# TensorE's steps in a loop: one place each for q, k, x and turned v, and a new order of products in a step

## The chip, the cores and the metric

The kernel runs on the 8 cores of one Trainium2 chip, as one program with different data. The time is the device time of the slowest core in microseconds (us). The kernel before took 532.09 us, the median of 3 runs (528.67 to 548.88).

## What is computed

x is (4, 192, 192, 64), float32: image, row, column, channel. It is normalised in 32 groups of 2 channels over the whole image, then goes through windowed attention (windows of 8 x 8 pixels, 64 tokens, 8 heads of 64, shifted by 4), and is added to the result.

```python
y = group_norm(x, 32 groups)
y = roll(y, (-4, -4)); windows of 8 x 8 -> x_inp (nw, 64 tokens, 64)
q = x_inp @ Wq * 64 ** -0.5; k, v = split(x_inp @ Wkv)
sim = q @ k.T + pos_emb            # per window and head, 64 x 64
out = softmax(sim) @ v             # 64 x 64 per head
out = out.reshape(nw, 64, 512) @ Wo + bo; roll back
return x + out
```

Each core has half an image: 288 windows. It reads the whole image for the sums of the group norm.

## The kernel before

**Tiles.** A core's windows are cut into 24 steps of 3 tiles (`TILES`), 72 tiles in all (a tile's number is `slot`). A tile holds 4 windows: 2 `w` by 2 sets `st`. All products on 64 x 64 blocks come in fours (`CORNERS`), one for each quarter of the array. Inputs of the projections are split in a high and a low float16 part (`x_hl`, `w_qkv`), three products for each (`PARTS`).

**Products of TensorE.** For a step: 3 projections of v (`project_v`, line 736, 6 products of 512 columns each), projections of q and k (`project_qk`, line 747), and for each tile `scores` (line 782, 64 products of 64 columns), `transposes` of the probabilities (line 796, 8 products of 128 x 128), `weigh` (line 815, 64 products) and, for a step, `output` (line 832, 64 products of 192 columns). q and k are projected for a pair of steps at once: a slice of 64 features takes 12 products of 384 columns, and half of the 16 slices are made in either step of the pair before. v is projected one step ahead.

**The ring.** All products go to 4 pairs of PSUM banks (`ring`, `PAIRS`). `ring_uses` numbers the uses in TensorE's order, and use n has pair n mod 4. `ring_filled` counts what TensorE has filled; `ring_free` of a pair counts what VectorE and ScalarE have read of it. TensorE waits for it before it fills a pair again (`wait_banks`), by a number that grows over the whole run.

**The other engines**, for each tile and half w. VectorE: `add_positions` (line 638), `maxima` (647), `sums` (659), `inverses` (665), and it reads k (623) and finishes the output (678). GpSimd: `below_max` (359, subtracts the row's maximum), `half_sums` (369, folds half w = 1 for the sum), `probabilities` (378) and the low part of x (387). ScalarE: `exps` (501), and it reads q (455), one k slice in four (467), v (479), the transposes (`read_pt`, 511) and the weighed values (`read_o`, 524), and makes the high part of x (438). SP turns v from tokens to head rows by 8 DMAs of 192 KB in a step (`turn_v`, line 307), at most 3 in flight, loads x by pairs of steps, and loads the residual and stores y.

**Order.** Each engine's order is written out by hand in its loop over the steps, and differs from the others'. x, q, k, v_tok, v_sb have two places each, by the parity of the step or pair. Ahead of the loop, `FIRST` projects 3 tiles of v and all 16 slices of q and k of the first pair. Ahead of all stands the group norm's statistics (18 loads of 512 KB, VectorE, up to 43 us).

Of the kernel before, what the change touches and what calls it, by code (L numbers as in the profile page):

```python
# [32 lines left out]
P = 128  # L33
# [16 lines left out]
HALF = HEADS // 2  # L50
SET_TOK = TILES * L
SIDE = WIN * SET_TOK
PAIR_TILES = 2 * TILES
PAIR_TOK = 2 * SET_TOK
PAIR_SIDE = 2 * SIDE
PAIRS = 4
V_FLYING = 3
CORNERS = ((0, 0), (1, 1), (0, 1), (1, 0))
# [3 lines left out]
AHEAD = (("v", 0), ("v", 1), ("q", 0), ("k", 0), ("v", 2), ("q", 1), ("k", 1), ("k", 2), ("q", 2), ("q", 3), ("k", 3))  # L62
SLICES_A_STEP = SLICES // 2


def part_ahead(step, which, steps):

    kind, n = AHEAD[which]
    if kind == "v":
        return (kind, step + 1, n) if step + 1 < steps else None  # L70
    pair = step // 2 + 1
    return (kind, pair, n + SLICES_A_STEP * (step % 2)) if 2 * pair < steps else None

FIRST = tuple((kind, 0, n) for kind, n in AHEAD) + tuple((kind, 0, n + SLICES_A_STEP) for kind, n in AHEAD if kind != "v")


def ring_uses(steps):

    uses = list(FIRST)

    def parts(step, first, last):
        for which in range(first, last):
            use = part_ahead(step, which, steps)
            if use is not None:
                uses.append(use)

    def tile(kind, slot):
        if 0 <= slot < TILES * steps:  # L90
            uses.append((kind, slot))

    for step in range(steps + 1):
        slot = TILES * step
        parts(step, 0, 1)
        tile("s", slot)
        parts(step, 1, 2)
        tile("o", slot - 3)
        parts(step, 2, 3)
        tile("t", slot - 2)  # L100

        parts(step, 3, 4)
        tile("s", slot + 1)
        parts(step, 4, 5)
        tile("o", slot - 2)
        parts(step, 5, 6)
        tile("t", slot - 1)
        parts(step, 6, 8)

        tile("s", slot + 2)  # L110
        tile("o", slot - 1)
        parts(step, 8, 11)
        tile("t", slot)
        if step >= 1:
            uses.append(("out", step - 1))
    fills = itertools.accumulate(2 if use[0] == "t" else 1 for use in uses)
    return {use: number for number, use in enumerate(uses)}, dict(zip(uses, fills))


def build(nc, x_ch, x_pairs, x_out, wq, wkv, wo, bo, pos, out):  # L120
    STEPS = x_out.shape[0]
    PAIRS_OF_STEPS = STEPS // 2
# [9 lines left out]
    use_of, fills_of = ring_uses(STEPS)  # L132

    ctx = ExitStack()
    with ctx:
# [24 lines left out]

        x_in = sb("x_in", [P, XBUF, PAIR_SIDE])

        x_hl = sb("x_hl", [P, 2, 2, PAIR_SIDE], F16)


        q_sb = sb("q_sb", [P, 2, SETS, PAIR_TILES, HEADS, L])
        k_sb = sb("k_sb", [P, 2, SETS, PAIR_TILES, HEADS, L])

        v_tok = sb("v_tok", [P, 2, SLICES, TILES, SETS, DH])
        v_sb = sb("v_sb", [P, 2, HEADS, TILES, SETS, DH])  # L170

        stage_flat = k_sb[:, :, :, :, :, :].rearrange("p a b c h n -> p (a b c h n)")
        stage = [stage_flat[:, i * CHUNK:(i + 1) * CHUNK] for i in range(STAGES)]
        w_f = stage_flat[:, STAGES * CHUNK:STAGES * CHUNK + 3 * INNER]
# [4 lines left out]
        e_sb = sb("e_sb", [P, 2, WIN, HEADS, L])  # L179
        avg = e_sb[:, 1, 1].rearrange("p h j -> p (h j)")[:, 0:P]  # L180
        e_half = sb("e_half", [P, HEADS, L // 2])
        probs = sb("probs", [P, 2, HEADS, WIN, L])
        row_max = sb("row_max", [P, WIN, HEADS])
        row_sum = sb("row_sum", [P, WIN, HEADS])
        row_inv = sb("row_inv", [P, 2, WIN, HEADS])

        pt_sb = sb("pt_sb", [P, HEADS, SETS * L])
# [28 lines left out]
        ring_filled = sem("ring_filled")  # L216
        ring_free = [sem(f"ring_free{i}") for i in range(PAIRS)]
        v_turned = [sem(f"v_turned{i}") for i in range(V_FLYING)]
        max_made = sem("max_made")
        sub_made = sem("sub_made")  # L220
        exp_made = sem("exp_made")
        half_made = sem("half_made")
        sum_made = sem("sum_made")
# [8 lines left out]
        def banks_of(use):  # L232
            return ring[use_of[use] % PAIRS]

        def free_of(use):
            return ring_free[use_of[use] % PAIRS]

        def wait_filled(eng, use, but=0):

            wait(eng, ring_filled, fills_of[use] - but)  # L240

        def wait_banks(eng, use):

            wait(eng, free_of(use), 2 * (use_of[use] // PAIRS))

        def wait_read(eng, use, banks=2):

            wait(eng, free_of(use), 2 * (use_of[use] // PAIRS) + banks)

        def wait_turned(eng, steps):  # L250

            for i, turned in enumerate(v_turned):
                wait(eng, turned, 16 * len(range(i, SLICES * steps, V_FLYING)))

        def of_pair(slot, half):
            return 2 * slot + half + 1
# [7 lines left out]
        def wait_x(eng, steps):  # L264

            wait(eng, x_first_made, min(steps, 2))
            wait(eng, x_made, steps - 2)

        def x_cols(step):

            return slice((step % 2) * SIDE, (step % 2 + 1) * SIDE)
# [14 lines left out]
        def _(sp):  # L286
# [43 lines left out]
            for step in range(STEPS):  # L330
# [4 lines left out]
                if step + 1 < STEPS:  # L335
                    turn_v(step + 1)
# [582 lines left out]
```

## Time and profile before

| | |
|---|---|
| median of 3 runs | 532.09 us (528.67 to 548.88) |
| the profiled execution | 534.58 us |
| its span, first to last instruction | 532.8 us (slowest core; the others 522.6 to 530.8) |
| TensorE busy | 460.4 us, 86% |
| ScalarE busy | 406.3 us, 76% |
| VectorE busy | 387.6 us, 73% |
| GpSimd busy | 364.7 us, 68% |
| granted TensorE clock, mean | 0.993 on cores 0 to 2, 1.000 on the others |
| chain that ended last | TensorE 79%, DMA 5%, "issue" 5% |

The shares are means over a start of 43 us in which only the statistics run, a middle of about 430 us, and an end. So the sections below read the profile by stages. "issue" is time in which an engine waited for nothing that the profile shows. Matmul ends are modelled, so a stretch is measured from start to start.

### The profile page before, as it was taken

Reading aid. Unit: us, or ns where it says so; the run is one execution under the profiler, and the core shown is the slowest. Engines: PE = TensorE matmul, PEld = TensorE weight load, DVE = VectorE, ACT = ScalarE, POOL = GpSimd, SP = SyncE. Lnnn points to the kernel's source line nnn. Section 1 sums busy time; section 2 is a strip of 40 time slices with the busy share of each in tenths; the row PEclk is TensorE's granted clock in tenths of the full one; section 3 lists DMA queues with packets and bytes.
Section 4 is the critical chain, followed back from the end, with each engine's and each line's share of the span. In section 5 each row is a group of like instructions: output and inputs, shape, how many; then the busy total and the mean of one; then the engine's idle time right before and its main releaser. Section 6 shows DMA issues by size and latency. Waiting matters only on the chain.

```text
span 532.8 us, 31733 instructions; the slowest of 8 cores (522.6 to 532.8 us)
## 1 busy us (share of the span) xinstructions
PE 460.4 (86%) x14074; PEld 347.8 (65%) x14074; DVE 387.6 (73%) x767; ACT 406.3 (76%) x846; POOL 364.7 (68%) x389
## 2 busy tenths in 40 slices
PE   0008889999999899999999999999999999999885
PEld 0003557768777577677777777776777777767774
DVE  2785697867967677777977877776786787686761
ACT  0206779888898688888988898898887889778653
POOL 0002288778777768768877777877877877677882
PEclk9999999999999899999999999999999999999989
DMA  8994542453354252353443345245334325325510
GB/s 205 327 308 90 149 121 64 122 153 86 100 151 107 78 151 70 115 153 82 122 133 101 99 138 135 85 119 156 81 100 136 101 73 151 94 62 152 134 37 17
DMA packets 40713, 64.70 MB, mean 121 GB/s; under 512 B 5632, under 2 KB 36352, under 8 KB 40576
## 3 DMA queue, kind: packets, MB, share of 16 engines
q1 hardware_dynamic: 40256, 61.88, 41.4%
q8 instruction: 111, 1.82, 1.5%
q10 hardware_dynamic: 320, 0.79, 0.6%
q14 instruction: 26, 0.21, 0.1%
HBM read 20.19 MB, written 4.72 MB: 47 GB/s over the span
## 4 chain that ended last, share of the span: by engine, by line
PE 79%; DMA 5%; issue 5%; POOL 4%; ACT 3%; DVE 2%; POOLq 0%; SPq 0%; ACTq 0%; DVEq 0%
PE ring L747 18%; PE ring L815 14%; PE ring L796 13%; PE ring L782 13%; PE ring L832 12%; PE ring L736 10%; DMA k_sb<-x_ch 5%; POOL e_in L359 2%; DVE stats L574 1%; POOL probs L378 1%; ACT q_sb L455 1%; ACT v_tok L479 1%; POOL e_half L369 1%; PE ring L719 0%; ACT e_sb L501 0%
## 5 line engine op out<-in xcount | busy, mean ns | idle before, releaser
L359 POOL TENSOR_TENSOR e_in<-s_pos,row_max 128x512 f32<-128x512 f32 x144 | 148.4, 1046 | 43.1 <-DVE row_max L647 40.0
L378 POOL TENSOR_TENSOR probs<-e_sb,row_inv 128x512 f32<-128x512 f32 x144 | 147.4, 1046 | 0.8 <-DVE row_inv L665 0.8
L747 PE MATMUL ring<-x_hl,w_qkv 64*64 64x384 f16 x2304 | 120.3, 327 | 8.5 <-issue 6.9
L638 DVE TENSOR_TENSOR s_pos<-ring,pos_up 128x512 f32<-128x512 f32 x144 | 92.4, 683 | 24.0 <-PE ring L782 23.9
L524 ACT ACTIVATE o_sb<-ring 128x512 f32<-128x512 f32 x144 | 79.1, 609 | 39.2 <-PE ring L815 38.5
L479 ACT ACTIVATE v_tok<-ring 128x512 f32<-128x512 f32 x144 | 78.9, 608 | 26.8 <-PE ring L736 21.2
L501 ACT ACTIVATE e_sb<-e_in 128x512 f32<-128x512 f32 x144 | 92.3, 665 | 8.1 <-POOL e_in L359 8.1
L369 POOL TENSOR_TENSOR e_half<-e_sb 128x256 f32<-128x256 f32 x72 | 52.8, 733 | 65.2 <-ACT e_sb L501 65.0
L815 PEld LDWEIGHTS ring<-pt_sb,v_sb 64*64 64x64 f32 x4608 | 76.6, 135 | 29.6 <-issue 28.0
L815 PE MATMUL ring<-pt_sb,v_sb 64*64 64x64 f32 x4608 | 86.4, 221 | 8.7 <-issue 6.9
L647 DVE TENSOR_REDUCE row_max<-s_pos 128x8 f32<-128x512 f32 x144 | 93.2, 675 | 0.0
L623 DVE COPY k_sb<-ring 128x384 f32<-128x384 f32 x144 | 71.2, 550 | 29.8 <-PE ring L747 29.8
L782 PEld LDWEIGHTS ring<-k_sb,q_sb 64*64 64x64 f32 x4608 | 79.2, 136 | 17.2 <-issue 12.3
L747 PEld LDWEIGHTS ring<-x_hl,w_qkv 64*64 64x64 f16 x2304 | 62.3, 107 | 37.6 <-issue 18.1
L782 PE MATMUL ring<-k_sb,q_sb 64*64 64x64 f32 x4608 | 83.4, 221 | 3.0 <-issue 1.7
L455 ACT ACTIVATE q_sb<-ring 128x384 f32<-128x384 f32 x192 | 82.3, 515 | 4.3 <-PE ring L747 4.3
L796 PE MATMUL ring<-ident,probs 128*128 128x128 f32 x576 | 80.4, 283 | 5.4 <-POOL probs L378 4.3
L511 ACT ACTIVATE pt_sb<-ring 128x512 f32<-128x512 f32 x144 | 81.8, 650 | 2.0 <-PE ring L796 2.0
L796 PEld LDWEIGHTS ring<-ident,probs 128*128 128x128 f32 x576 | 62.7, 143 | 26.5 <-issue 19.9
L832 PE MATMUL ring<-o_sb,w_out 64*64 64x192 f32 x1536 | 68.2, 325 | 1.8 <-ACT o_sb L524 1.2
L832 PEld LDWEIGHTS ring<-o_sb,w_out 64*64 64x64 f32 x1536 | 59.0, 133 | 7.6 <-issue 4.7
L678 DVE SCALAR_TENSOR_TENSOR y_sb<-ring,bo_sb,res 128x192 f32<-128x192 f32 x48 | 17.8, 412 | 62.3 <-PE ring L832 62.3
(39 smaller groups left out, 281.8 us busy)
## 6 DMA issues: line engine op xcount, KB each, us to landing
v_sb<-v_tok SPq DMA_DIRECT2D x192, 192.0 KB
k_sb<-x_ch SPq DMA_DIRECT2D x18, 512.0 KB, 8.8
x_in<-x_pairs SPq DMA_DIRECT2D x12, 384.0 KB, 4.0
res<-x_out SPq DMA_DIRECT2D x24, 192.0 KB, 3.5
out<-y_sb SPq DMA_DIRECT2D x24, 192.0 KB, 3.7
k_sb<-wkv ACTq DMA_DIRECT2D x2, 256.0 KB, 10.7
k_sb<-wq ACTq DMA_DIRECT2D x2, 128.0 KB, 8.9
e_in<-pos SPq DMA_DIRECT2D x2, 128.0 KB, 9.0
```

The source lines that it names most:

```text
L359: pool.tensor_tensor(e_in[:, w], s_pos[:, w], row_max[:, w, :, None].broadcast_to([P, HEADS, L]), ALU.subtract).then_inc(sub_made, 1)
L378: pool.tensor_tensor(probs[:, par, :, w, :], e_sb[:, par, w], row_inv[:, par, w, :, None].broadcast_to([P, HEADS, L]), ALU.mult).then_inc( ...
L455: nc.scalar.activation(head_rows(q_sb, pair, st, s), tokens_of(banks_of(use)[st]), ACT.Copy).then_inc(free_of(use), 1)
L479: nc.scalar.activation(v_tok[:, step % 2, :, tile, st, :], banks_of(use)[st][:, :].rearrange("p (s d) -> p s d", d=DH), ACT.Copy, scale=1. ...
L501: nc.scalar.activation(e_sb[:, slot % 2, w], e_in[:, w], ACT.Exp, scale=1.0 / SIM_UP).then_inc(exp_made, 1)
L638: nc.vector.tensor_tensor(s_pos[:, w].rearrange("p h (t s) -> p h t s", s=SLICES), banks_of(use)[w][:, :].rearrange("p (h s t) -> p h t s" ...
L647: nc.vector.reduce_max(row_max[:, w], s_pos[:, w], AX.X).then_inc(max_made, 1)
L747: last = mm(banks_of(use)[st][w * DH:(w + 1) * DH, 0:PAIR_TOK], w_qkv[r, w_part, col:col + DH], x_hl[r, pair % 2, x_part].rearrange("p (a ...
L782: last = mm(banks_of(use)[w][st * L:(st + 1) * L, h * L:(h + 1) * L], q_sb[r, pair % 2, st, tile, h, :], k_sb[r, pair % 2, st, tile, h, :] ...
L796: last = nc.tensor.transpose(banks_of(use)[half][:, h * P:(h + 1) * P], probs[:, slot % 2, half * HALF + h].rearrange("p w j -> p (w j)"), ...
L815: last = mm(banks_of(use)[w][st * DH:(st + 1) * DH, h * L:(h + 1) * L], v_sb[r, step % 2, h, tile, st, :], pt_sb[r, h, st * L:(st + 1) * L ...
L832: last = mm(banks_of(use)[st][w * C:(w + 1) * C, 0:SET_TOK], w_out[r, s, :], o_sb[r, s, w].rearrange("p a h t -> p (a h t)"), start=s == 0 ...
```

## The change

It takes q, k and x by single steps, so that each step has the same work and the same addresses, and writes TensorE's steps 2 to 22 as one loop that runs 21 times.

- q and k: a use of the ring is now two slices of one step: 24 products of 192 columns, 8 uses in a step, one step ahead. `q_sb`, `k_sb`, `x_hl` and `v_sb` have one place; `v_tok`, `e_sb` and `row_inv` three, `probs` three. The buffers of the statistics no longer lie in `k_sb`.
- Transposes: 16 products of a 64-row half, 64 columns each, one bank for each set, instead of 8 of 128 x 128.
- The ring: a use's pair is given by the table `PLACES`. `ring_free` of a pair is taken down by 2 by TensorE each time (`take_banks`), so that waits are on constants. VectorE frees a score's pair by an instruction of its own behind the maximum (`release_scores`).
- TensorE's order in a step is new: the weighing and the transposes of older tiles come first, the output two steps later instead of one, all of v ahead of q and k.
- One v tile of three is read by VectorE instead of ScalarE; of 8 q/k uses ScalarE reads 5 and VectorE 3. The second sum of the last two tiles of a step comes one tile later.
- SP turns v in two parts, tile 0 (8 DMAs of 64 KB) and tiles 1 and 2 (8 of 128 KB), each when the step before has been weighed.

```diff
-AHEAD = (("v", 0), ("v", 1), ("q", 0), ("k", 0), ("v", 2), ("q", 1), ("k", 1), ("k", 2), ("q", 2), ("q", 3), ("k", 3))
+AHEAD = (("v", 0), ("v", 1), ("v", 2), ("q", 0), ("k", 0), ("k", 1), ("q", 1), ("k", 2), ("q", 2), ("k", 3), ("q", 3))
+PLACES = (0, 2, 3, 1, 3, 0, 2, 3, 1, 0, 2, 3, 1, 0, 2, 3, 1, 0, 2, 3, 1)
...
+            def take_banks(use):
+                if use in taken_over:
+                    pe.wait_ge(free_of(use), 2)
+                    pe.sem_inc(free_of(use), -2)
...
-                kind, pair, s = use
-                col = (INNER if kind == "k" else 0) + s * DH
-                for i, (x_part, w_part) in enumerate(PARTS):
-                    for st, w in CORNERS:
-                        r = slice(st * C, (st + 1) * C)
-                        last = mm(banks_of(use)[st][w * DH:(w + 1) * DH, 0:PAIR_TOK], w_qkv[r, w_part, col:col + DH],
-                                  x_hl[r, pair % 2, x_part].rearrange("p (a w n) -> p w a n", w=WIN, n=L)[:, w],
-                                  start=i == 0, stop=i == len(PARTS) - 1)
+                kind, _, n = use
+                for s in (2 * n, 2 * n + 1):
+                    col = (INNER if kind == "k" else 0) + s * DH
+                    for i, (x_part, w_part) in enumerate(PARTS):
+                        for st, w in CORNERS:
+                            r = slice(st * C, (st + 1) * C)
+                            of_slice = banks_of(use)[st][w * DH:(w + 1) * DH, 0:2 * SET_TOK].rearrange(
+                                "p (a s n) -> p s a n", s=2, n=L)[:, s % 2]
+                            last = mm(of_slice, w_qkv[r, w_part, col:col + DH],
+                                      x_hl[r, x_part].rearrange("p (a w n) -> p w a n", w=WIN, n=L)[:, w],
+                                      start=i == 0, stop=i == len(PARTS) - 1)
...
-                for half in range(2):
-                    for h in range(HALF):
-                        last = nc.tensor.transpose(banks_of(use)[half][:, h * P:(h + 1) * P],
-                                                   probs[:, slot % 2, half * HALF + h].rearrange("p w j -> p (w j)"),
-                                                   ident[:, :])
-                    last.then_inc(ring_filled, 1)
+                for h in range(HEADS):
+                    for st in range(SETS):
+                        r = slice(st * L, (st + 1) * L)
+                        last = nc.tensor.transpose(banks_of(use)[st][:, h * L:(h + 1) * L],
+                                                   probs[r, slot % TILES, h].rearrange("p w j -> p (w j)"), ident[r, r])
+                last.then_inc(ring_filled, 1)
...
-            for step in range(STEPS + 1):
+            def work(step):
                 slot = TILES * step
-                project(part(step, 0))
-                scores(slot)
-                project(part(step, 1))
+                weigh(slot - 4)
+                transposes(slot - 3)
+                scores(slot)
+
+                output(step - 2)
                 weigh(slot - 3)
-                project(part(step, 2))
+                scores(slot + 1)
                 transposes(slot - 2)
+                project(part(step, 0))
+                project(part(step, 1))
 
+                project(part(step, 2))
+                scores(slot + 2)
                 project(part(step, 3))
-                scores(slot + 1)
                 project(part(step, 4))
                 weigh(slot - 2)
                 project(part(step, 5))
                 transposes(slot - 1)
                 project(part(step, 6))
                 project(part(step, 7))
-
-                scores(slot + 2)
-                weigh(slot - 1)
                 project(part(step, 8))
                 project(part(step, 9))
                 project(part(step, 10))
-                transposes(slot)
-                output(step - 1)
+            pe.wait_ge(out_loaded, OUT_LOADS * 16)
+            for step in range(FULL):
+                work(step)
+            with nc.Fori(0, STEPS - 1 - FULL, 1, engines=(mybir.EngineType.PE,), head_slot={mybir.EngineType.PE: 0}):
+                work(FULL)
+            for step in range(STEPS - 1, STEPS + LAG):
+                work(step)
...
             def turn_v(step, chunk):
+                first, end = CHUNKS_OF_V[chunk]
+                for tile in range(first, end):
+                    wait_passed_on(sp, ("v", step, tile))
+                wait_filled(sp, ("o", TILES * (step - 1) + end - 1))
```

On VectorE, in a middle step of before, from the additions of the step's last tile to the next step's first (`s_pos` the scores with positions, `row_max` the maxima, `row_sum` the sums):

```order
L623 COPY k_sb<-ring_0 128x48x8
L623 COPY k_sb<-ring_1 128x48x8
L638 TENSOR_TENSOR s_pos<-ring_0,pos_up 128x512
L638 TENSOR_TENSOR s_pos<-ring_1,pos_up 128x512
L659 TENSOR_REDUCE row_sum<-e_sb 128x8
L647 TENSOR_REDUCE row_max<-s_pos 128x8 x2
L659 TENSOR_REDUCE row_sum<-e_half 128x8
L665 RECIPROCAL row_inv<-row_sum 128x16
L678 SCALAR_TENSOR_TENSOR y_sb<-ring_0,bo_sb,res 128x192
L678 SCALAR_TENSOR_TENSOR y_sb<-ring_1,bo_sb,res 128x192
L598 TENSOR_SCALAR x_in<-x_in,gn_tab 128x384
```

And there in the changed kernel, from the read of v, which is new on this engine:

```order
L576 TENSOR_SCALAR v_tok<-ring_0 128x8x64
L576 TENSOR_SCALAR v_tok<-ring_1 128x8x64
L592 TENSOR_TENSOR s_pos<-ring_1,pos_up 128x512
L592 TENSOR_TENSOR s_pos<-ring_0,pos_up 128x512
L621 TENSOR_REDUCE row_sum<-e_half 128x8
L609 TENSOR_REDUCE row_max<-s_pos 128x8
L559 COPY k_sb<-ring_0 128x24x16
L559 COPY k_sb<-ring_1 128x24x16
L628 RECIPROCAL row_inv<-row_sum 128x16
L559 COPY q_sb<-ring_0 128x24x16
L559 COPY q_sb<-ring_1 128x24x16
```

The last tile's second maximum and its sums now come behind three reads of the ring, and the sum of the tile before stands between the additions and the release of the scores' banks.

On GpSimd, a step of before, in the middle of the run (`e_in` the subtraction, `probs` the probabilities, `x_hl` the low part of x):

```order
L369 TENSOR_TENSOR e_half<-e_sb 128x256
L359 TENSOR_TENSOR e_in<-s_pos,row_max 128x512 x2
L378 TENSOR_TENSOR probs<-e_sb,row_inv 128x8x64 x2
L369 TENSOR_TENSOR e_half<-e_sb 128x256
L359 TENSOR_TENSOR e_in<-s_pos,row_max 128x512 x2
L378 TENSOR_TENSOR probs<-e_sb,row_inv 128x8x64 x2
L387 TENSOR_TENSOR x_hl<-x_in,x_hl 128x384
```

And the first part of a step in the changed kernel:

```order
L354 TENSOR_TENSOR probs<-e_sb,row_inv 128x8x64 x2
L347 TENSOR_TENSOR e_half<-e_sb 128x256
L337 TENSOR_TENSOR e_in<-s_pos,row_max 128x512 x2
L363 TENSOR_TENSOR x_hl<-x_in,x_hl 128x384
L354 TENSOR_TENSOR probs<-e_sb,row_inv 128x8x64
L337 TENSOR_TENSOR e_in<-s_pos,row_max 128x512 x2
```

The low part of x moved from behind the second tile's probabilities, where it is made for the step four later, to behind the first tile's subtractions, where it is made for the next step, whose v TensorE projects in the middle of this one.

## Rows read from the trace of the kernel before

**Rows 1.** The page, busy time (share of the span) and instructions of TensorE:

```profile
PE 460.4 (86%) x14074; PEld 347.8 (65%) x14074; DVE 387.6 (73%) x767; ACT 406.3 (76%) x846; POOL 364.7 (68%) x389
```

**Rows 2.** Windows by stage: stretch, us, busy of each engine, TensorE's clock, DMA:

```profile
45.50:59.70 14.20, 12.85 (x217) 6.14 (x216) 7.33 (x16) 13.18 (x31) 3.25 (x3) 1.00 0.47 123
59.70:73.30 13.60, 10.33 (x308) 7.04 (x308) 11.18 (x22) 9.68 (x21) 8.03 (x9) 1.00 0.40 109
73.30:93.40 20.10, 19.25 (x589) 14.59 (x588) 15.54 (x32) 17.72 (x38) 18.45 (x20) 1.00 0.32 83
93.40:484.10 390.70, 376.85 (x11724) 286.73 (x11720) 298.74 (x598) 331.82 (x699) 302.16 (x320) 1.00 0.41 113
484.10:500.80 16.70, 14.82 (x492) 11.90 (x494) 11.78 (x23) 12.87 (x25) 14.07 (x15) 1.00 0.44 118
500.80:532.80 32.00, 22.69 (x752) 19.71 (x744) 14.57 (x30) 15.49 (x29) 18.09 (x20) 0.94 0.17 52
```

**Rows 3.** Timeline of TensorE, one step: start us, us, line, shapes:

```profile
229.74 2.83 PE L832 MATMUL ring<-o_sb,w_out 64*64 64x192 f32 x64
232.50 0.82 PE L736 MATMUL ring<-w_qkv,x_hl 64*128 64x512 f16 x6
233.25 1.16 PE L782 MATMUL ring<-k_sb,q_sb 64*64 64x64 f32 x64
234.34 0.82 PE L736 MATMUL ring<-w_qkv,x_hl 64*128 64x512 f16 x6
...
240.98 0.67 PE L747 MATMUL ring<-x_hl,w_qkv 64*64 64x384 f16 x12
241.58 1.09 PE L796 MATMUL ring<-ident,probs 128*128 128x128 f32 x8
242.60 1.17 PE L747 MATMUL ring<-x_hl,w_qkv 64*64 64x384 f16 x24
243.60 1.10 PE L782 MATMUL ring<-k_sb,q_sb 64*64 64x64 f32 x64
244.53 1.16 PE L815 MATMUL ring<-pt_sb,v_sb 64*64 64x64 f32 x64
...
248.27 0.39 PE L832 MATMUL ring<-o_sb,w_out 64*64 64x192 f32 x4
```

**Rows 4.** Waits of TensorE: who waited for whom, us in total, times, longest:

```profile
PE ring L815 <- issue: 6.9, 8, 1.2
PE ring L747 <- issue: 6.9, 7, 2.5
```

**Rows 5.** The page, the DMA queue that brings TensorE's instructions:

```profile
q8 instruction: 111, 1.82, 1.5%
```

**Rows 6.** Timeline of TensorE, the first score products:

```profile
59.73 1.16 PE L782 MATMUL ring<-k_sb,q_sb 64*64 64x64 f32 x64 [0.96 <-ACT k_sb L467]
```

**Rows 7.** The page, ScalarE's reads of v: busy, mean ns | idle before:

```profile
L479 ACT ACTIVATE v_tok<-ring 128x512 f32<-128x512 f32 x144 | 78.9, 608 | 26.8 <-PE ring L736 21.2
```

**Rows 8.** Timelines of TensorE, VectorE and GpSimd behind one score product; GpSimd's low part:

```profile
290.15 1.16 PE L782 MATMUL ring<-k_sb,q_sb 64*64 64x64 f32 x64
291.38 1.29 DVE L638 TENSOR_TENSOR s_pos<-ring,pos_up 128x512 f32<-128x512 f32 x2 [0.62 <-PE ring L782]
292.58 0.68 DVE L647 TENSOR_REDUCE row_max<-s_pos 128x8 f32<-128x512 f32 x1
293.34 2.23 POOL L359 TENSOR_TENSOR e_in<-s_pos,row_max 128x512 f32<-128x512 f32 x2 [0.58 <-DVE row_max L647]
302.88 0.91 POOL L387 TENSOR_TENSOR x_hl<-x_in,x_hl 128x384 f16<-128x384 f32 x1
```

**Rows 9.** Timeline of SP's queue, the eight pieces of one turned v:

```profile
264.26 7.79 SPq L307 DMA_DIRECT2D v_sb<-v_tok  x8
```

**Rows 10.** Timeline of TensorE, the last output product:

```profile
526.81 2.83 PE L832 MATMUL ring<-o_sb,w_out 64*64 64x192 f32 x64 [1.20 <-ACT o_sb L524]
```

More of the change, by code:

```diff
@@ L120, in build, with part, out @@
-def build(nc, x_ch, x_pairs, x_out, wq, wkv, wo, bo, pos, out):
+    return (kind, step + 1, n) if step + 1 < steps else None
+def ring_uses(steps):
+    def part(step, which):
+        return part_ahead(step, which, steps)
+    def tile(kind, slot):
+        return (kind, slot) if 0 <= slot < TILES * steps else None
+    def out(step):
+        return ("out", step) if 0 <= step < steps else None
+    order = [(use, (n + 1) % PAIRS) for n, use in enumerate(FIRST)]
+    for step in range(steps + LAG):
+        slot = TILES * step
+        row = (
+                tile("o", slot - 4), tile("t", slot - 3), tile("s", slot), out(step - 2), tile("o", slot - 3),
+                tile("s", slot + 1), tile("t", slot - 2), part(step, 0), part(step, 1), part(step, 2),
+                tile("s", slot + 2), part(step, 3), part(step, 4), tile("o", slot - 2), part(step, 5),
+                tile("t", slot - 1), part(step, 6), part(step, 7), part(step, 8), part(step, 9), part(step, 10),
+        )
+        order += [(use, pair) for use, pair in zip(row, PLACES) if use is not None]
+    number = {use: n for n, (use, _) in enumerate(order)}
+    after, latest = {}, {}
+    for use, pair in order:
+        if pair in latest:
+            after[latest[pair]] = use
+        latest[pair] = use
+    return number, dict(order), after
@@ L232, in banks_of, with wait_filled, wait_passed_on @@
         def banks_of(use):
-            return ring[use_of[use] % PAIRS]
+            return ring[pair_of[use]]
         def free_of(use):
[L236 to L256, printed above, removed]
+            return ring_free[pair_of[use]]
+        def wait_filled(eng, *uses):
+            wait(eng, ring_filled, max((use_of[use] + 1 for use in uses if use in use_of), default=0))
+        def wait_passed_on(eng, *uses):
+            wait_filled(eng, *(after[use] for use in uses))
         def is_slot(slot):
@@ L528, in _ @@
-            for step in range(STEPS + 1):
+                wait_filled(act, use, ("out", step - 1))
+                nc.scalar.activation(o_sb[:, :, w, tile].rearrange("p s h t -> p h s t"),
+                                     banks_of(use)[w][:, :].rearrange("p (h s t) -> p h s t", h=HEADS, s=SLICES),
+                                     ACT.Copy).then_inc(free_of(use), 1)
+            for step in range(STEPS + LAG):
                 slot = TILES * step
+                read_o(slot - 4, 0)
+                read_o(slot - 4, 1)
+                read_pt(slot - 3, 0)
@@ L629, in add_positions @@
+            for n in range(4):
+                read_k(("k", 0, n))
             def add_positions(slot, w):
@@ L824, in output @@
                 use = ("out", step)
-                if step == 0:
-                    pe.wait_ge(out_loaded, OUT_LOADS * 16)
-                wait_read(pe, ("o", TILES * (step + 1) - 1))
-                wait_banks(pe, use)
+                for tile in range(TILES):
+                    wait_kept(("o", TILES * step + tile), use)
+                take_banks(use)
                 for s in range(SLICES):
```

493 lines of the change are left out of this document (219 added, 274 removed).

## The prediction

> **What bounds the kernel now.** I read the busy shares first: TensorE works 460.4 of 532.8 us [rows 1]. Then the windows by stage [rows 2]: in the twenty steps from 93.4 to 484.1 us TensorE is busy 376.85 of 390.70 us (96%), ScalarE 331.82, VectorE 298.74, GpSimd 302.16. So a step lasts 390.70 / 20 = 19.53 us, and TensorE's own row sets it. At the two ends it doesn't: the filling (45.5 to 59.7), the first step, and the last 48.7 us, where TensorE is busy only 37.5 us.
>
> Next the timeline of TensorE over one step without a hole [rows 3]: from 229.74 to 248.27 it takes 18.53 us. The mean step is 1.0 us longer. Where that comes from is in the list of waits [rows 4]: 6.9 us before line 815, 6.9 before line 747, up to 2.5 at once, and released by nothing that the profile shows ("issue"). No engine was late. TensorE's 14074 matmuls and 14074 weight loads came through the instruction queue in 111 packets, 1.82 MB [rows 5], so about 65 bytes for each and some 250 in a packet. My reading is that these holes are packets that came late. It is an inference from what is absent (a releaser), not shown.
>
> In the timeline I also see a price for changing the shape in which the array is cut: a projection of q or k takes 0.60 us ahead of the 128*128 transposes (240.98 to 241.58), but 0.50 (two in 1.00, 242.60 to 243.60) ahead of scores, which have its own 64*64 shape. That is 0.09 us at a border. A score product between two projections of v takes 1.09, one that stays among 64*64 products 0.93 [rows 3].
>
> **The change part by part.** All is set against the profiled execution: span 532.8, time 534.6, so 1.8 us around the span. It lies 0.5% above the median shown, 532.1.
>
> *Filling.* Before, 3 v and 16 q/k projections (12 matmuls each) run before the first score product at 59.73 us [rows 6]. After: 3 v and 8 projections of 24 matmuls with half the columns, so half the work. 8 x 12 matmuls of 384 columns at 0.50 a dozen are 4.0 us less on TensorE; ScalarE and VectorE read 8 fewer pairs of 384-column banks, and one half of x less is split. I take 5.4 us, first scores at 54.3; bounds 4.0 and 7.1 (half of the stretch).
>
> *First step.* 13.6 us in [rows 2]. The first v projection of it now needs the low half of x, which GpSimd makes behind both subtractions of the first tile. I leave 13.7.
>
> *Second step.* 20.1 us before. The output product (2.76, from 229.74 to 232.50) and one weighing (0.93) move out of it, since the output comes two steps later, and borders fall away: 20.1 - 2.8 - 0.9 - 0.5 - 0.7 of the mean stall = 15.2.
>
> *A step of the loop.* Before, the 64*64, 64*128 and 128*128 products alternate so that there are 12 borders in a step; after, v follows the transposes (both now 64*128) and there are 6. 6 x 0.09 = 0.54: 18.53 - 0.54 = 17.99. The 96 matmuls of 384 columns for q and k become 192 of 192 columns: the same columns. Four 64-column products with their loads pass in 0.93 / 16 = 0.058 us [rows 3], four of 192 columns need 0.50 / 6 = 0.083, so loads and issue aren't their limit; bounds 0 and 0.2 us, I take 0.1. The transposes are the unknown: 8 of 128 x 128 become 16 of a 64-row half, 64 columns moving. The weights are still 128 columns wide, and their loads are spaced as the products are: 1.02 us for 8. Do two halves run side by side? Line 736 has that shape, and its 6 products of 512 columns pass in 0.75 us; one after another at 2.4 GHz they would need 6 x 512 / 2400 = 1.28. So they do, and I take 1.02 again. Bounds: 0.56 if only the moving columns count, 1.9 if the halves serialise. The stalls of [rows 4] go, if the loop's body (706 matmuls, 706 loads, some 40 semaphore instructions: below six packets) stays in the engine. The semaphore steps of `take_banks` and the branch at the loop's end I put at 0.1, bounded by 0 and by the 2.5 of [rows 4]. 17.99 + 0.1 + 0.1 = 18.2, 21 times: 382.2. The twenty steps before were 390.7.
>
> *Is TensorE still the bound?* ScalarE: 331.82 / 20 = 16.6 less one v tile (two reads at 608 ns, [rows 7]) = 15.4. VectorE: 14.9 plus two such reads, 16.2, with its waits on its own additions. GpSimd 15.1. All below 18.2, but VectorE by 2 us only. Now q, k, x and turned v have one place each, so each has a deadline inside the step. The tightest I find: scores of tile 0 start 2.05 us into the step, v starts 6.5 us later (0.98 + 2.68 + 0.93 + 1.02 + 0.93). In the trace a score product that starts at 290.15 has its addition at 291.38, its maximum at 292.58, its subtraction at 293.34 [rows 8]: 3.2 us. Two subtractions of 1.0 and the low half (0.91) end 6.1 us after the start. That leaves 0.4. The banks of the last score tile are freed about 0.2 us before k 1 wants them, since a sum now stands ahead of the release in VectorE's row, and what queues behind k 1 is the last transposes and four projections. q 3 and k 3 are read 0.8 to 1.0 us before the next scores. Turning v by tiles 1 and 2: the eight pieces go out in 7.8 us [rows 9]; they may start 1.2 us into the step and are wanted at 12.6. Then tile 0 follows in SP's queue, 7 us more, and the store and the residual behind it; 15 of 18 us are full, none late. So all of it is covered, thinly.
>
> *Tail.* Before, steps 22 and 23 carry no q/k projections, and run by the other engines' chain: 16.7 + 32.0 us [rows 2]. After, only step 23 is so. Its scores fall at 2, 6.6 and 8.6 us; GpSimd, (15.1 - 0.9) / 3 = 4.7 us a tile, has the last tile's probabilities 23.5 us in; then come transposes (1.02), a read of both banks (as line 479's, 2 x 0.61), a weighing (1.16) and another read, with their hand-overs 4.9 us, so 28.4, and from the output product to the end it is 532.8 - 526.8 = 6.0 as before [rows 10]: 34.4.
>
> *Sum.* 54.3 + 13.7 + 15.2 + 382.2 + 34.4 = 499.8 span; + 1.8 = 501.6. By parts against before: -5.4, +0.1, -4.9, -8.5, -14.3 = -33.0.
>
> A rule that speaks against the loop: the Trainium skill, "Runtime: NRT & Kernel Launch", section "Instruction fetch mechanics", says that a taken branch whose target isn't in the current two-page window stalls until the page is fetched, while it gives TensorE 128 KiB, that is 2048 instructions. By the window this body would be fetched anew at each turn; by the 2048 it stays. The trace has no backward branch and can't tell; the rival below prices it by its own rows.
>
> **Rivals.**
> 1. *The branch back pays a fetch each time* (the other side). The stalls of [rows 4] show what waiting for a packet can cost: up to 2.5 us. TensorE is the bound, so nothing hides it: 21 x 2.5 = 52, 554 us, slower. It decides from (545.3 - 501.6) / 21 = 2.1 us a turn. For: 111 packets for 28148 instructions, so each came once and none too many. Against, weakly: 13.8 us of stall over 111 packets are 0.12 each, so a packet asked for in time costs nothing, and within a step each of the six can be asked for in time; only the one behind the branch can't. 0.08, since the forecast's own reading (a packet that is in stays in) has no row against it.
> 2. *The halves of the transposes serialise.* 72 tiles x 0.87 = 63: 564 us. Against: line 736. 0.04.
> 3. *The single places bind.* One of the deadlines of 0.2 to 0.4 us is missed by as much as it is wide or twice that, each step: 0.8 us x 21 = 17, 518 us (514 to 535). For: VectorE has the least slack and more waits on itself. 0.22.
> 4. *Transposes follow their 64 columns.* 0.45 less, three times: 16.9 a step, VectorE then the bound at about that. 21 x 1.3 = 27: 474 us. For: half as many moving columns; against: loads and products have the same pitch now. 0.08.
> 5. *The loop does nothing for the stalls*: holes of 0.7 us stay, 516 us. It falls together with 3.
>
> **How the numbers follow.** Forecast 0.58 (490 to 513). Cases 3 and 5 together 0.22, half of them below 523.9, which is 2% under 534.6 (about what a measurement of this kernel can tell from no change). Faster: 0.58 + 0.08 + 0.12 = 0.78; within 2%: 0.10; slower: 0.12. The range 484 to 531 leaves out cases 1, 2, 4 and the edge of 3.
>
> **What would show it.** The instruction queue's packets fall from 111 to about 25 (right) or rise above 130 (rival 1). TensorE's period in the loop is 18.2, the same in every turn; waits before v on the low half, before k 1 on VectorE's addition, or before scores on q or k mean rival 3. Transposes take 1.0 us a tile. First scores at 54.3, the last output product 6 us before the end. The forecast is wrong if the period is above 18.8, or if "issue" stands before the first weighing of each turn.

## The result and the profile after

The changed kernel takes 700.53 us, the median of 4 runs (698.87 to 702.35), against 531.19 for the kernel before (528.67 to 548.88): 1.321 times as long, 95% interval 1.3136 to 1.3283. The forecast of 501.6 us had the sign wrong. In some executions one die ran at a lower granted clock than the other; the comparisons leave these out, and where only one execution of a kernel was free of it, its time stands beside the median. The profiled execution took 701.89 us, its span is 700.1.

From the page of the changed kernel, the lines that answer to [rows 1] and [rows 5], TensorE's clock, and the first read of x:

```profile
PE 505.3 (72%) x16954; PEld 431.2 (62%) x16954; DVE 411.8 (59%) x814; ACT 391.1 (56%) x798; POOL 366.8 (52%) x390
PEclk9999997686776777876867876977866867779985
q8 instruction: 23, 0.38, 0.3%
L546 DVE TENSOR_SCALAR x_in<-x_in,gn_tab 128x384 f32<-128x384 f32 x24 | 11.4, 474 | 173.8 <-DMA x_in<-x_steps 173.8
```

The instruction packets fell from 111 to 23, and none of the 23 starts between 123 and 651 us, so the loop's body stays in the engine. But no engine is busy for more than 72% of the span, and VectorE sat for 173.8 us waiting for a load of x. The waits of all engines (who waited for whom, us in total, times, longest), in place of [rows 4]:

```profile
POOL e_in L337 <- DVE row_max L609: 210.7, 66, 15.1
ACT e_sb L453 <- POOL e_in L337: 189.6, 27, 10.8
DVE x_in L546 <- DMA x_in<-x_steps: 173.8, 20, 11.9
...
PE ring L799 <- issue: 117.9, 22, 7.4
```

Each of four engines waits: GpSimd for VectorE, ScalarE for GpSimd, VectorE for a DMA, and TensorE for something that isn't named. One turn of the loop in the timelines of TensorE, SP's queue, VectorE, GpSimd and ScalarE, in that order (start us, us; as [rows 3] and [rows 8]):

```profile
340.71 1.25 PE L799 MATMUL ring<-pt_sb,v_sb 64*64 64x64 f32 x64
341.89 0.76 PE L778 MATMUL ring<-ident,probs 64*128 64x64 f32 x16
342.58 1.31 PE L763 MATMUL ring<-k_sb,q_sb 64*64 64x64 f32 x64
343.70 3.35 PE L814 MATMUL ring<-o_sb,w_out 64*64 64x192 f32 x64
352.45 1.99 PE L799 MATMUL ring<-pt_sb,v_sb 64*64 64x64 f32 x64 [5.41 <-issue]
...
367.73 1.25 PE L799 MATMUL ring<-pt_sb,v_sb 64*64 64x64 f32 x64
...
342.10 5.91 SPq L284 DMA_DIRECT2D v_sb<-v_tok  x8
348.05 0.59 SPq L265 DMA_DIRECT2D x_in<-x_steps  x1
...
350.63 0.48 DVE L546 TENSOR_SCALAR x_in<-x_in,gn_tab 128x384 f32<-128x384 f32 x1 [8.23 <-DMA x_in<-x_steps]
351.02 1.28 DVE L592 TENSOR_TENSOR s_pos<-ring,pos_up 128x512 f32<-128x512 f32 x2
...
352.98 2.04 POOL L337 TENSOR_TENSOR e_in<-s_pos,row_max 128x512 f32<-128x512 f32 x2 [7.52 <-DVE row_max L609]
...
354.05 0.63 ACT L453 ACTIVATE e_sb<-e_in 128x512 f32<-128x512 f32 x1 [8.50 <-POOL e_in L337]
```

Read it as a circle. The weighing at 340.71 is of the last tile that uses the old turned v. Only when it is done may SP's queue write tiles 1 and 2 of the new one (342.10), and those eight pieces take 5.91 us. The load of x stands behind them in the queue (348.05). Its data let VectorE normalise x for the step after next at 350.63, and that instruction stands at the start of VectorE's step, ahead of the additions of scores (351.02) that TensorE had finished 7 us before. The additions free the pair of banks that the next weighing (352.45) needs. TensorE then runs the rest of its step up to the next last weighing (367.73), and the circle begins again. From 340.71 to 352.45 are 11.7 us, the rest 15.3, together 27.0. The last turn is the only one with no load of x for a later step, and it lasts 16.99 us, from the weighing at 633.16 to the one at 650.14 (17.0 to 19.3 on the eight cores, where the turns before it take 25 to 31). The profile puts TensorE's hole down to "issue", most likely since TensorE takes banks by a semaphore step of its own (`take_banks`); the name says only that no releaser was seen.

The window of the loop's steps and a little behind them, in place of the fourth row of [rows 2]:

```profile
93.40:655.00 561.60, 442.58 (x15026) 382.45 (x15023) 337.67 (x675) 339.34 (x699) 322.66 (x339) 0.76 0.30 82
```

The granted clock is 0.76, a mean between the two levels 1.2 and 2.4 GHz: the first weighing behind the hole takes 1.99 us, against 1.25 ahead of it. So the holes also slow TensorE's own work: 505.3 us busy on the page for the 16954 products that take 426.7 in the next kernel, where the holes are gone and the clock in the middle is 1.00.

### The profile page after: what moved, and what is told of

It is laid out like the page before. It is cut to its first block and busy times, and to the rows that moved or that the text cites. A ratio compares the mean times of both kernels' runs of the same rounds, so it can differ in the third digit from the quotient of the medians.

```text
span 700.1 us, 38224 instructions; the slowest of 8 cores (693.9 to 700.1 us)
## 1 busy us (share of the span) xinstructions
PE 505.3 (72%) x16954; PEld 431.2 (62%) x16954; DVE 411.8 (59%) x814; ACT 391.1 (56%) x798; POOL 366.8 (52%) x390
## 5 line engine op out<-in xcount | busy, mean ns | idle before, releaser
L799 PE MATMUL ring<-pt_sb,v_sb 64*64 64x64 f32 x4608 | 106.2, 257 | 133.8 <-issue 117.9
L799 PEld LDWEIGHTS ring<-pt_sb,v_sb 64*64 64x64 f32 x4608 | 98.5, 169 | 143.4 <-issue 142.5
L728 PE MATMUL ring<-x_hl,w_qkv 64*64 64x192 f16 x4608 | 124.1, 262 | 4.1 <-issue 3.4
L728 PEld LDWEIGHTS ring<-x_hl,w_qkv 64*64 64x64 f16 x4608 | 109.0, 117 | 8.6 <-issue 6.8
L546 DVE TENSOR_SCALAR x_in<-x_in,gn_tab 128x384 f32<-128x384 f32 x24 | 11.4, 474 | 173.8 <-DMA x_in<-x_steps 173.8
L763 PE MATMUL ring<-k_sb,q_sb 64*64 64x64 f32 x4608 | 105.3, 255 | 6.6 <-issue 3.9
L419 ACT ACTIVATE q_sb<-ring 128x384 f32<-128x384 f32 x146 | 63.5, 499 | 8.4 <-PE ring L728 5.0
L714 PE MATMUL ring<-w_qkv,x_hl 64*128 64x512 f16 x432 | 66.2, 460 | 1.7 <-PEq L701 1.6
L559 DVE COPY k_sb<-ring 128x384 f32<-128x384 f32 x100 | 50.8, 550 | 20.8 <-PE ring L728 20.6
L778 PE MATMUL ring<-ident,probs 64*128 64x64 f32 x1152 | 60.0, 257 | 3.0 <-PEq L701 2.0
L778 PEld LDWEIGHTS ring<-ident,probs 64*128 64x128 f32 x1152 | 48.9, 161 | 11.5 <-issue 6.6
```

The lines of the kernel that those rows point to most:

```text
L728: last = mm(of_slice, w_qkv[r, w_part, col:col + DH], x_hl[r, x_part].rearrange("p (a w n) -> p w a n", w=WIN, n=L)[:, w], start=i == 0, s ...
L763: last = mm(banks_of(use)[w][st * L:(st + 1) * L, h * L:(h + 1) * L], q_sb[r, st, tile, h, :], k_sb[r, st, tile, h, :], start=True, stop=True)
L778: last = nc.tensor.transpose(banks_of(use)[st][:, h * L:(h + 1) * L], probs[r, slot % TILES, h].rearrange("p w j -> p (w j)"), ident[r, r])
L799: last = mm(banks_of(use)[w][st * DH:(st + 1) * DH, h * L:(h + 1) * L], v_sb[r, h, tile, st, :], pt_sb[r, st, h, :], start=True, stop=True)
```

## The experiments

### The load of x ahead of turned v

```diff
+            load_x(1 + XBUF)
...
-                load_x(step + XBUF)
...
+                load_x(step + 1 + XBUF)
                 if step < STEPS:
                     turn_v(step, 1)
```

> The changed kernel with one edit: SP issues the load of x for step n+3 ahead of the eight pieces of turned v for tiles 1 and 2 of step n, not behind them. Theory A (what binds is the x load behind the pieces, which VectorE waits for at the start of its step with the next additions queued behind it; 173.8 us of waits before line 546): those waits go to under 5 us, TensorE's period falls from 26.9 to 17 to 18.5 us, the granted clock goes back above 0.95, time 480 to 510 us. Theory B (the one place of turned v or the banks that are freed late bind, and the x load only coincides): the period stays above 23 us, time over 600. Theory C (the clock fell by itself, by the new shapes or the loop, and the rest follows): clock stays near 0.79, time 560 to 640.

Measured: 508.13 us in the profiled execution; median 521.89 (508.13 to 554.06, 4 runs), the kernel before beside it 536.63 (530.73 to 552.7, 7 runs). One DMA moved ahead of eight others takes 192 us away, and the granted clock comes back by itself, as theory A has it. Its page:

```profile
PE 426.7 (84%) x16954; PEld 371.3 (73%) x16954; DVE 408.0 (81%) x814; ACT 382.8 (76%) x798; POOL 367.7 (73%) x390
```

The window of its middle (columns as in [rows 2]):

```profile
116.00:442.00 326.00, 323.03 (x13501) 285.87 (x13496) 302.47 (x612) 298.55 (x632) 292.34 (x307) 1.00 0.49 128
```

TensorE is busy 323.03 of 326.00 us. Timeline of TensorE, one turn of the loop:

```profile
302.48 1.16 PE L764 MATMUL ring<-k_sb,q_sb 64*64 64x64 f32 x64
...
308.04 0.71 PE L779 MATMUL ring<-ident,probs 64*128 64x64 f32 x16
308.88 2.12 PE L715 MATMUL ring<-w_qkv,x_hl 64*128 64x512 f16 x18
...
317.73 1.16 PE L800 MATMUL ring<-pt_sb,v_sb 64*64 64x64 f32 x64
318.82 0.71 PE L779 MATMUL ring<-ident,probs 64*128 64x64 f32 x16
319.46 0.75 PE L764 MATMUL ring<-k_sb,q_sb 64*64 64x64 f32 x36
```

The period is 16.98 us (302.48 to 319.46), and where one turn ends and the next begins (ahead of the weighing at 317.73) nothing can be seen. A tile's transposes take 0.64 (318.82 to 319.46), but 0.84 where v comes behind them (308.04 to 308.88). That is a wait too short for the view to list: v needs the low part of x, which GpSimd has ready at 308.58, and on all cores v starts 0.30 us behind it (median). GpSimd's row, and TensorE's rows in a later kernel, where the low part is ready 1.9 us ahead:

```profile
307.67 0.91 POOL L364 TENSOR_TENSOR x_hl<-x_in,x_hl 128x384 f16<-128x384 f32 x1
...
317.68 0.71 PE L781 MATMUL ring<-ident,probs 64*128 64x64 f32 x16
318.23 2.11 PE L717 MATMUL ring<-w_qkv,x_hl 64*128 64x512 f16 x18
```

There it is 0.55. So some 0.3 of the 16.98 us is a wait, and the dense step is 16.7.

### Only the end of the circle: x normalised at the end of VectorE's step

In the changed kernel `normalise(step + 2)` moves from behind `inverses(slot - 2)` to the end of the step; SP's queue is untouched.

> The changed kernel with one edit on the other side of the same wait: SP's queue as in the changed kernel, but VectorE normalises x of step n+2 at the end of its step n, not at the start. Theory A: the load still lands 9 us into the step, but nothing of the step is queued behind the wait; as the first run of this call within 2%, 480 to 515 us. Theory B: above 600 us as the changed kernel. Theory C: 560 to 640 us at a clock near 0.79.

Measured: 514.75 us (512.74 to 528.8, 4 runs), 0.964 of before, interval 0.9537 to 0.975. The circle is cut at another of its links, and all but some 7 us of the same time comes back; where those go is shown with the last kernel. So it was the chain from the load to the additions, not the load by itself.

### The same without the loop

The kernel with the load moved, `nc.Fori(...)` replaced by `for _ in range(...)`: the same products in the same order, written out.

> The first run's kernel (x load ahead of the pieces) with TensorE's 21 steps written out instead of the loop. Theory A (the holes named issue were instruction packets that came late, and the loop removes them): the instruction queue has about 137 packets instead of 23, holes named issue on TensorE come back, 10 to 25 us in total, and the time is 8 to 25 us above the first run. Rival (the holes had another cause, the loop gives nothing): within 3 us of the first run.

Measured: 653.1 us (648.86 to 656.17), 1.223 of before (1.2119 to 1.2349). It is 145 us above the loop, far more than either side had expected (8 to 25, or 3). The instruction queue on its page, and TensorE's waits:

```profile
q8 instruction: 135, 2.21, 1.6%
```

```profile
PE ring L729 <- issue: 31.5, 28, 2.8
PE ring L800 <- issue: 25.1, 26, 2.1
PE ring L764 <- issue: 22.1, 19, 3.3
```

No product is added or dropped, and holes with no releaser, 1.1 us on average and up to 3.3, appear all over the step. In the kernel before, the same holes were 15.8 us in all, 13.8 of them in [rows 4]. Are they packets that came late? Read from the traces for every core: 90% of the holes over 0.3 us in the middle of the unrolled kernel end 2.2 to 3.1 us behind the start of a packet (median 2.6), though packets start some 4 us apart; in the kernel before it is the same, with a median of 2.5. The clock doesn't set the time: the core of these rows had 0.868 on average and another 0.950, and both spans are 654.4 us.

### A loop whose body is two steps

```diff
+            work(FULL)
-            with nc.Fori(0, STEPS - 1 - FULL, 1, ...):
+            with nc.Fori(0, (STEPS - 1 - FULL) // 2, 1, ...):
+                work(FULL)
                 work(FULL)
```

> The first run's kernel with a loop body of two steps: one step ahead of the loop, then 10 turns of 1412 matmuls and their loads, about 11.4 packets of instructions, more than the 2048 instructions that the Trainium skill gives TensorE. Theory A (a packet that is in stays in as long as the body is small enough): here each packet is fetched again at each turn, 130 to 140 packets, and the branch back shows a hole of 1.5 to 3 us named issue at each of 9 turns: 20 to 45 us above the first run. If bodies of any size stay in, packets stay under 40 and the time is that of the first run within 3 us.

Measured: 681.36 us (678.39 to 684.03), 1.279 of before (1.2667 to 1.2904). The instruction queue on its page, a wait of TensorE, and its timeline at a turn's end:

```profile
q8 instruction: 143, 2.34, 1.6%
```

```profile
PE ring L800 <- PEq L702: 44.0, 15, 7.8
```

```profile
325.13 1.99 PE L800 MATMUL ring<-pt_sb,v_sb 64*64 64x64 f32 x64 [3.33 <-PEq L702]
```

A body of some 2900 instructions is fetched anew in each turn. So it has the packets of the unrolled kernel, and its time is 173 us above the short body, not 20 to 45 as expected. Beyond the unrolled kernel it costs 28 us, with 29 us more of waits at line 800 than with the short body (14.8, 6 times). A hole of 2.7 to 4.3 us stands before the first weighing of each of the 10 turns, the first turn, which has no branch back ahead of it, included: about 3 us a turn.

### Instructions by themselves: 128 tiny products in a step

Ahead of each output product stand 64 calls of a product with one column, overwritten by the real ones. One kernel adds them to the kernel before, the other to the loop kernel with the load moved and its tail mended (502.06 us, below):

```diff
+                for _ in range(16):
+                    for st, w in CORNERS:
+                        r = slice(st * DH, (st + 1) * DH)
+                        mm(banks_of(use)[st][w * C:(w + 1) * C, 0:1], w_out[r, 0, :], o_sb[r, 0, w, 0, 0, 0:1],
+                           start=True, stop=True)
```

> The kernel before with 64 more products of one column (and their weight loads) in each output product, overwritten by the real ones: 128 more instructions a step, half an instruction packet. On TensorE four of them cost about as much as four 64-column products, 0.058 us: 0.93 us a step. Theory F (packets of instructions come no faster than one in some 4.1 us, as their starts in the trace show, and this nearly binds the kernel before: 4.6 packets in 19.5 us): 1.4 to 2.0 us a step, 33 to 49 us in all. Rival (TensorE's products bind and the holes are accidents): 0.9 us a step, 20 to 24 us.

> The same 64 products added to the first run of this call (x load and the last pieces moved, steps 2 to 22 as a loop; the body grows from about 5.7 to 6.2 packets). Theory F: no packet is fetched in the loop, so only TensorE's own 0.93 us a step counts: 18 to 24 us above the first run of this call, and 23 to 26 packets. If the body no longer fits, packets rise above 130 and the time by over 100 us.

The traces show 128 products for the 64 calls, with as many loads: 256 instructions in a step, twice what the expectations reckoned with. Kernel before with them, profiled 633.6 us (median 637.26, 633.25 to 656.41), a line of its page and its timeline of TensorE:

```profile
q8 instruction: 135, 2.21, 1.5%
```

```profile
327.13 2.04 PE L832 MATMUL ring<-o_sb,w_out 64*64 64x1 f32 x128
328.99 0.35 PE L837 MATMUL ring<-o_sb,w_out 64*64 64x192 f32 x1
```

Loop with them, 552.65 us in the profiled execution (median 584.74, 552.65 to 615.18), the same two views:

```profile
q8 instruction: 27, 0.44, 0.4%
```

```profile
311.24 1.99 PE L817 MATMUL ring<-o_sb,w_out 64*64 64x1 f32 x128
313.08 2.81 PE L822 MATMUL ring<-o_sb,w_out 64*64 64x192 f32 x64
```

They take 1.86 us of TensorE's row in the one and 1.84 in the other. In the loop a step becomes (552.65 - 502.06) / 24 = 2.1 us longer, about what they take. In the kernel before it becomes (633.6 - 534.58) / 24 = 4.1 us longer (3.6 to 4.5 on the eight cores). There 24 more packets came for 24 steps, so a packet costs 4.1 us, twice the work that is in it. The granted clock in the middle is lower there, 0.94, but the same products leave it at 1.00 in the loop.

Read one by one from the trace, the packets on the slowest core of the kernel before start 4.07 us apart (median), those of the unrolled kernel 4.15, hardly ever closer than 3.3. Between 93 us and the last 50 us the mean distance is 4.23 in the kernel before, 4.23 with the tiny products and 4.32 unrolled. Yet TensorE's dense work for one packet differs: 18.53 us for 111 / 24 = 4.6 packets is 4.0, (18.53 + 1.86) / 5.6 is 3.6, and 16.7 for the (135 - 23) / 20 = 5.6 packets of the new step is 3.0. So the distance isn't set by how fast the products use the instructions up. In the kernel before, 111 / 24 x 4.07 = 18.8 us stand against 18.53 of dense products [rows 3]: at 96% busy it already stood at about the rate at which instructions come in.

### Transposes of 128 x 128 in the loop

The kernel with the load moved, with 8 full transposes for a tile instead of 16 halves, two banks by heads.

> The first run's kernel with the transposes of before: 8 products of 128 x 128 for a tile, instead of 16 of a 64-row half. In the first run 16 take 0.64 us from start to start ahead of a projection, before 8 took 1.02. Theory A (TensorE is dense in the loop, so its own durations set the period, and the halves run side by side with their 64 columns): the period goes from 16.98 to 18.1 to 18.6 us (0.38 for each of 3 tiles, and the borders around v and the transposes come back), time 25 to 35 us above the first run. Rival (another engine sets about 17 us): less than 10 us above it.

Measured: 528.19 us in the profiled execution (median 544.95, 528.19 to 547.96), 20 us above the kernel with halves, between the 25 to 35 of the theory and the under 10 of the rival. Timeline of TensorE:

```profile
299.85 1.09 PE L779 MATMUL ring<-ident,probs 128*128 128x128 f32 x8
300.87 2.12 PE L716 MATMUL ring<-w_qkv,x_hl 64*128 64x512 f16 x18
...
318.80 0.39 PE L716 MATMUL ring<-w_qkv,x_hl 64*128 64x512 f16 x2
```

A tile's transposes take 1.02 again, as before the change, and the period is 17.93, 0.95 more. Two tiles give 0.38 each; the third gives 0.18, since 0.84 against 1.02 stand there: behind full transposes v no longer waits for the low part of x.

### The tail, and both remedies together

In the last step of the kernel with the load moved, SP's queue stores y (which waits for the output) ahead of the second half of the last turned v:

```profile
480.08 0.35 SPq L272 DMA_DIRECT2D out<-y_sb  x1
480.47 0.44 SPq L268 DMA_DIRECT2D res<-x_out  x1
481.02 7.60 SPq L284 DMA_DIRECT2D v_sb<-v_tok  x8
...
490.78 1.98 PE L800 MATMUL ring<-pt_sb,v_sb 64*64 64x64 f32 x64 [9.19 <-PEq L702]
```

The next kernel calls `turn_v(23, 1)` ahead of the wait for that store.

> The first run's kernel (x load ahead of the pieces) and, for the last step only, the eight pieces of tiles 1 and 2 ahead of the wait for the output of step 21 and its store. In the first run TensorE is idle for 9.19 us in the last 16 us, ahead of the weighing of tile 70, and the pieces it waits for go out at 481.0, right behind that store at 480.1, while the weighing that frees their place ended at 474.6. Theory A: the idle time falls to 3 to 4 us and the time is 4 to 7 us below the first run's undisturbed execution (508.1): 501 to 504, ratio to before about 0.945. Rival: probabilities or reads are as late as the pieces, gain under 2 us.

Measured: 502.06 us, 6 us below the kernel with the load moved; median 515.89 (502.06 to 521.38, 8 runs) against 532.65 (529.49 to 552.54, 11 runs). Each side of these 6 us is one execution, but the traces agree: cores 4 to 7 take 494.9 to 499.3 us against 500.3 to 506.0, and the longest wait before that weighing falls from 9.2 to 3.3 us. Then the same with `normalise(step + 2)` at the end of the step too:

> The loop kernel with both remedies: the x load ahead of the first half of turned v in SyncE's queue (with turned v ahead of the store in the last step), and VectorE's normalisation of x for step+2 at the end of its step rather than at the start. My theory: each of the two alone already takes away the wait that closed the 26.9 us cycle, and TensorE's row, dense at 16.98 us a step, is what is left; so both together are worth nothing more than the first: 502 us (499 to 506), the same period of 17.0. Rival: in the kernel with the load alone TensorE still waits a little for VectorE somewhere in each step, so that a VectorE free of the early normalisation gives back the few tenths of a step between dense work and period: 21 x 0.1 to 0.3 = 2 to 6 us less, 496 to 500. Second rival: the normalisation at the end comes too late for step+2's low half or its turned x, a wait of 0.3 to 0.6 us a step appears as it may do in the kernel with that edit alone (514 us): 508 to 514.

Measured: 507.07 us (506.11 to 520.73, 7 runs), 0.956 of before (0.9542 to 0.9577). By its wait it is the second rival and not the first theory, though its time lies 1 us below that rival's range. Timelines of VectorE, GpSimd and TensorE:

```profile
289.97 0.49 DVE L549 TENSOR_SCALAR x_in<-x_in,gn_tab 128x384 f32<-128x384 f32 x1
...
290.89 0.25 DVE L631 RECIPROCAL row_inv<-row_sum 128x16 f32<-128x16 f32 x1
...
291.23 2.04 POOL L357 TENSOR_TENSOR probs<-e_sb,row_inv 128x512 f32<-128x512 f32 x2 [0.98 <-DVE row_inv L631]
...
295.92 0.91 POOL L366 TENSOR_TENSOR x_hl<-x_in,x_hl 128x384 f16<-128x384 f32 x1
...
297.16 2.12 PE L717 MATMUL ring<-w_qkv,x_hl 64*128 64x512 f16 x18 [0.48 <-PEq L704]
```

The normalisation now stands ahead of the next sum and its inverse; GpSimd's probabilities start that much later, the low part of x behind them too, and v, which here too starts 0.3 us behind the low part, is listed with 0.48 us of idle time before it in each step. The period is 17.34 (299.21 to 316.55 for the score product behind v), 0.36 above 16.98. The kernel with the normalisation alone has the same wait, 0.46. So the load's place is the better remedy, and the kernel without the normalisation moved is the fastest found, by 5 us and on one execution of 502.06.

## Why the prediction was wrong

The parts, in us, as predicted, in the changed kernel, and in the kernel with the load moved. Steps 2 to 22 run from the first weighing of step 2 (93.20 and 93.50) to that of step 23 (650.14 and 453.65):

| part | predicted | changed | load moved |
|---|---|---|---|
| to the first scores | 54.3 | 54.05 | 54.75 |
| first two steps | 28.9 | 39.15 | 38.75 |
| steps 2 to 22 (one) | 382.2 (18.2) | 556.9 (26.5) | 360.15 (17.15) |
| step 23 and the tail | 34.4 | 49.96 | 52.75 |
| span | 499.8 | 700.1 | 506.4 |

**The step that failed** is in "Is TensorE still the bound?": "15 of 18 us are full, none late". It added up the occupancy of SP's queue and asked when turned v is wanted, but not who waits for the load of x behind its pieces. The load is for two steps ahead, which sounds early; but VectorE takes it at the head of its step, with the additions of the current scores behind it. The prediction names the store and the residual in SP's queue, and not this load. It is worth 192 us. Two edits at either end of the chain show it, and so does the last turn of the changed kernel, 16.99 us with no load to wait for.

**Filling**: right, 54.05 for 54.3.

**The first two steps**: 10 us too little. They are unrolled, so their longer stream of instructions comes at the packets' pace: holes named "issue" (1.89, 1.47, 0.79 us in the kernel with the load moved) stand there, two more (0.90, 1.00) in the first turn, and they are gone from the second turn on. Waits of the filling chain are in it too; how much each has isn't separated.

**The loop's step**: once the circle was cut, 16.98 against 18.2. The transposes' term was mis-sized: 0.64 for a tile (0.84 with the wait ahead of v), not 1.02. The halves do run side by side, and their time goes mostly by their moving columns; this was rival 4, at 0.08, whose step of 16.9 is what was measured, though TensorE bound it and not VectorE (323.03 against 302.47 busy of 326.00 us). The argument that loads and products keep their common pitch was wrong. Of the 1.22 us it is 0.95, as the kernel with full transposes has 17.93; the other 0.27 are the rest of that sum: the two terms of 0.1 that were added for 192-column products and semaphores are not seen, and 0.07 more is saved.

**The stalls**: the prediction took [rows 4] for packets that came late by accident, 0.7 us a step. The reading was right in kind, as the holes end at a nearly fixed distance behind a packet's start, but it isn't an accident: the packets of a step needed 18.8 us, the dense products 18.53. The new step has 5.6 packets, so written out, at the mean distance of 4.32, it comes to 24.2 us, and from step 2 to step 23 the unrolled kernel takes 24.3 a step (91.65 to 602.82). The loop is what makes the other half of the change possible (145 us), and rival 5, that it does nothing for the stalls, is the contrary of what was seen.

**Rival 1**, a fetch at each branch back: false for this body (23 packets, no hole at the turns), true with two steps in it, at about 3 us a turn on top of the packets' pace. Its bound of 2.5 from [rows 4] was near. The Trainium skill, "Runtime: NRT & Kernel Launch", section "Instruction fetch mechanics", gives TensorE 2048 instructions and speaks of a two-page window for a taken branch. The traces fit the first and not the second: bodies of about 1460 and 1710 instructions stay, one of 2900 doesn't. The same section says that crossing a block is mostly hidden; here the measurement differs, with 4.1 us for each packet of 256 short instructions.

**Rival 2**, halves one after another: false. **Rival 3**, deadlines of single places: the kind was right and gave the only warning, but its price of 0.8 us a step was less than a tenth of what a closed circle costs (26.5 - 17.15 = 9.4). Its tightest deadline, the low part of x with 0.4 us to spare, is the one that is missed once the circle is cut. The low part ends 6.1 us behind the start of the scores (302.48 to 308.58), just as worked out; but the shorter transposes bring v 0.4 us earlier, and v waits some 0.3. The normalisation at the end of the step makes the period 0.36 longer still.

**Tail**: 34.4 predicted, 52.75 with the load moved, 6 of it by the store ahead of turned v. TensorE's clock is 0.70 there, and each weighing behind a wait takes 1.99 us for 1.16. The sum of the terms came out near 506.4 only since the loop's error (-22) and those of the two ends (+28) cancel.

## What to carry to other kernels

When a buffer loses its second place, write for each transfer the whole row it stands in: what must end before it starts, and what the engine that takes its data has queued behind that wait. If both ends meet in one engine's row, the chain is a circle, and its length replaces the period, however idle every engine is. Second, count instructions as well as columns: divide a step's instructions by the rate at which packets arrive in the trace, and compare it with the dense step before you call TensorE's row the bound.

## What the runs showed of the hardware

- TensorE's instruction packets (16 KB; 24 more came for 24 x 256 added instructions) start 4.07 us apart (median) in the kernel before and 4.15 unrolled, and hardly ever closer than 3.3, whether the dense work of a packet is 4.0 or 3.0 us, and though a packet's own transfer takes 0.9 to 2.5 us, 1.1 to 1.2 in the median. What sets the distance stays open.
- A hole in TensorE's row that comes from a late packet ends 2.2 to 3.1 us behind the packet's start (90% of them, in the unrolled kernel).
- A loop's branch back costs nothing that can be seen while the body stays in the engine (1460 and 1710 instructions). With 2900 a turn begins with a hole of about 3 us.
- Transposes of 64-row halves, in pairs of 64 columns: 16 in 0.64 us ahead of scores or q and k and 0.55 ahead of v, against 8 of 128 x 128 in 1.02.
- 64 float32 calls with one moving column are 128 products in the trace and take 1.84 us: 14 ns for each, as much as one of 64 columns (0.93 / 64 = 14.5).
